# Score products of the second diagonal block: 128 query columns instead of 256

### What does this kernel compute?

```python
q = jnp.concatenate([q_content, q_rope], axis=-1)      # 16 heads, 8 + 32 values each
k = jnp.concatenate([k_content, k_rope], axis=-1)
scores = jnp.einsum('bhqd,bhkd->bhqk', q, k) * scale
causal = jnp.tril(jnp.ones((Tx, Tx), dtype=bool))
scores = jnp.where(causal[None, None], scores, jnp.float32(-jnp.inf))
attn = jax.nn.softmax(scores, axis=-1)
out = jnp.einsum('bhqk,bhkd->bhqd', attn, v)           # Tx = 1024
```

### What does the change do?

In a step of the second diagonal block (`diagonal == 1`) each of the two score products takes query columns 128 to 255 of the chunk and writes columns 128 to 255 of its head's part of the bank. All other steps are as before. Nothing else is changed.

```diff
                 diagonal = j - QB * c
+                seen = slice(max(diagonal, 0) * P, Q)
                 for hh in range(2):
                     h = HG * g + 2 * p + hh
-                    ins = nc.tensor.matmul(ps[:, hh * Q:(hh + 1) * Q], k_stack[j // HB][0:NROW, h, j % HB * P:(j % HB + 1) * P],
-                                           q_stack[c * Q // H][0:NROW, h, c * Q % H:c * Q % H + Q], start=(hh == 0 or diagonal < 0), stop=diagonal < 0)
+                    at = c * Q % H + seen.start
+                    ins = nc.tensor.matmul(ps[:, hh * Q + seen.start:(hh + 1) * Q], k_stack[j // HB][0:NROW, h, j % HB * P:(j % HB + 1) * P],
+                                           q_stack[c * Q // H][0:NROW, h, at:at + Q - seen.start], start=(hh == 0 or diagonal < 0), stop=diagonal < 0)
```

### Where does the old version spend its time?

One profiled execution on the slowest core, in us unless ns is written; L12 is line 12 of the kernel. 1 busy time (PEld: TensorE's weight loads), 2 busy tenths in 40 slices (PEclk: granted clock), 3 DMA queues, 4 the chain that ended last, 5 costly groups with the idle time before them and its releaser, 6 DMA issues. The chain is left out here.

```text
span 294.8 us, 5045 instructions; the slowest of 8 cores (286.8 to 294.8 us)
## 1 busy us (share of the span) xinstructions
PE 256.2 (87%) x1652; PEld 163.0 (55%) x1652; DVE 194.8 (66%) x589; ACT 161.0 (55%) x323; POOL 106.2 (36%) x124
## 2 busy tenths in 40 slices
PE   0798998769799799999999699999999999495696
PEld 0423644335455456667766277766667765273574
DVE  2245699799878878888888337867896771302730
ACT  2154989665436346656656355546877576322412
POOL 3196589994232860642169600000000030000300
PEclk9996999988999799999999699999999999657759
DMA  7440358389570284789100000000000000000001
GB/s 217 128 66 10 62 82 118 62 128 130 70 108 18 85 117 48 111 111 126 53 3 0 1 0 3 1 3 1 2 0 3 1 4 0 2 0 0 0 0 38
DMA packets 6633, 14.11 MB, mean 48 GB/s; under 512 B 1706, under 2 KB 2602, under 8 KB 6602
## 3 DMA queue, kind: packets, MB, share of 16 engines
q0 software_dynamic: 3344, 8.43, 20.6%
q1 hardware_dynamic: 2688, 4.40, 6.8%
q10 hardware_dynamic: 576, 0.97, 1.1%
HBM read 3.95 MB, written 0.26 MB: 14 GB/s over the span
## 5 line engine op out<-in xcount | busy, mean ns | idle before, releaser
L736 ACT ACTIVATE probs<-shared 128x512 f32<-128x512 f32 (+1 forms) x160 | 79.9, 561 | 51.4 <-PE shared L513 19.8
L912 DVE CUSTOM_DVE_ANT_0 shared<-shared,future_strip 128x128 f32<-128x128 f32 (+3 forms) x128 | 61.1, 502 | 16.6 <-PE shared L488 16.1
L508 PE MATMUL shared<-q,k 123*128 123x256 f32 x320 | 60.3, 307 | 3.5 <-DMA q<-m_parts 2.7
L488 PE MATMUL shared<-k,q 121*128 121x512 f32 (+2 forms) x192 | 61.6, 400 | 1.5 <-ACT qkvT L680 0.8
L508 PEld LDWEIGHTS shared<-q,k 123*128 123x128 f32 x320 | 47.4, 191 | 14.9 <-issue 6.8
L915 DVE TENSOR_REDUCE mx<-shared 128x1 f32<-128x512 f32 x64 | 44.0, 687 | 9.3 <-PE shared L488 8.7
L1072 POOL TENSOR_TENSOR rstd<-var_eps,half_neg 128x2 f32<-128x2 f32 (+1 forms) x10 | 8.8, 881 | 97.3 <-DVE var_eps L842 97.3
L533 PE MATMUL acc<-probs,v_all 128*32 128x256 f32 (+1 forms) x640 | 42.5, 370 | 0.7 <-ACT probs L736 0.7
L488 PEld LDWEIGHTS shared<-k,q 121*128 121x128 f32 x192 | 33.0, 194 | 17.6 <-issue 11.0
L533 PEld LDWEIGHTS acc<-probs,v_all 128*32 128x32 f32 x640 | 15.7, 110 | 18.4 <-issue 10.2
L467 PE MATMUL shared<-rope,pick 128*96 128x512 f32 x64 | 21.2, 462 | 4.4 <-DVE rope L894 1.7
(11 more groups left out here) (141 smaller groups left out, 369.4 us busy)
## 6 DMA issues: line engine op xcount, KB each, us to landing
q<-rope POOLq DMA_DIRECT2D x12, 256.0 KB, 5.6
k<-rope POOLq DMA_DIRECT2D x6, 256.0 KB, 7.5
k<-probs POOLq DMA_DIRECT2D x6, 256.0 KB, 6.2
table<-rope_table SPq DMA_DIRECT2D x2, 512.0 KB, 6.1
q<-cont SPq DMA_DIRECT2D x12, 64.0 KB
k<-cont SPq DMA_DIRECT2D x12, 64.0 KB
q<-cont POOLq DMA_DIRECT2D x12, 64.0 KB, 7.3
k<-cont POOLq DMA_DIRECT2D x12, 64.0 KB, 7.2
```

Of the source, the lines that this page charges most:

```text
L488: give(nc.tensor.matmul(ps[:, 0:wide], q_stack[i // HB][0:FLAG_ROW + 1, HG * g + h, i % HB * P:(i % HB + 1) * P], k_stack[kh][0:FLAG_ROW + ...
L508: ins = nc.tensor.matmul(ps[:, hh * Q:(hh + 1) * Q], k_stack[j // HB][0:NROW, h, j % HB * P:(j % HB + 1) * P], q_stack[c * Q // H][0:NROW, ...
L736: freed(nc.scalar.activation(dst, src, ACT.Exp, scale=SCALE), "step", n)
L912: ins = nc.vector.tensor_tensor_reduce(ps, ps, future_strip[:, H - width:H], 1.0, NEVER, ALU.add, ALU.max, accum_out=dst)
```

### How fast was the old version?

| | |
|---|---|
| median of 3 runs | 297.08 us (296.37 to 297.1) |
| profiled execution | 296.84 us |
| its span, slowest core | 294.8 us (cores 286.8 to 294.8) |
| granted TensorE clock, that core | 0.919 |
| TensorE busy | 256.2 us, 87% |
| weight loads | 163.0 us, 55% |
| VectorE busy | 194.8 us, 66% |
| ScalarE busy | 161.0 us, 55% |
| GpSimd busy | 106.2 us, 36% |
| score products (line 508) | 320, 60.3 us busy |
| masks (line 513) | 64, 18.2 us busy |

### Did it help?

New time over old: 1.0088, so slower.

The kernel with the change takes 300.59 us (median of 20 executions, 297.8 to 301.82); the kernel before takes 297.38 us in the same comparison (20 executions). The ratio is 1.0088, interval 1.0064 to 1.0111: slower by 0.9%, about 2.6 us.

What follows compares the result with a forecast made beforehand. The prediction took TensorE to bound the kernel where the change acts. 64 halved score products at 0.035 us each save 2.2 us: 297.1 - 2.2 = 294.9 us, range 293.3 to 304.6 us.

Steps and rivals of the forecast that it cites:

- TensorE bounds the attention, and a halved product saves 0.035 us: Second diagonal steps: TensorE busy every microsecond from 180 to 225 us; 64 score products save an estimated 0.035 us each, 2.2 us.
- The prediction's lower bound: Narrow score products: starts perhaps no closer than the 0.10 us of line 420's 128x32 products, saving 0.02 us each, 1.3 us.
- All of it reaches the end of the attention: Attention: the 2.2 us came off the kernel time in full, though a few tenths may be lost before 135 us.
- Nothing moves behind the attention: After the last values product: no wait, transfer or buffer moves, and the sum had no term there.
- The strongest way to the other side: Narrow score products at the unrounded 32-bit rate: 0.12 us more each, 7.7 us, giving 304.5 us; slower had chance 0.38.

### Why was the prediction wrong?

The prediction was 294.9 us, faster by 2.2 us, with a range of 293.3 to 304.6 us. The kernel took 300.59 us, against 297.38 us before: slower by 0.9%.

The main cause is the granted clock of TensorE behind the attention. Call "the tail" the time from the start of the last values product (which sums up exponentials times values) to the end of a core's span. It took 38.6 us on six of eight cores and 44.7 us on two before, and 43.2 to 44.7 us on seven of eight with the change, with the same instructions. A "low stretch" is a time at the lower clock level, 1.2 of 2.4 GHz.

- **TensorE bounds the attention, and a halved product saves 0.035 us.** Right in size. A step of two narrow products and a mask takes 0.30 us instead of 0.36 us, 0.03 us for each product, 32 x 0.06 = 1.9 us. The prediction's lower bound, 0.10 us a product from eight records of 32 columns, is no floor: a narrow product takes 0.09 us (and those eight records are two for each of four products). The Trainium skill, "TensorE: Matmul & The Clock Gate", section "Back-to-back issue gap", gives about 81 ns for a load and a product of 128 columns in a stream; the trace has 0.09 us.
- **All of it reaches the end of the attention.** Half right. Between two cores with the same low stretches, one of each kernel, the time from the first score product to the last values product was 179.3 us before (68.9 to 248.2) and 178.3 us after (70.0 to 248.3): 1.0 us. Of this 0.7 us are gained behind the low stretch that ends at 167 to 168 us there, where TensorE pauses for only 1.0 to 1.1 us in 80 us. The rest was lost in waits: TensorE's pauses between the same two points grew from 8.8 to 9.6 us.
- **Nothing moves behind the attention.** This is the step that failed. The sum put the part behind the last values product at no change, without a reason; no term stood for its clock. With the change the clock fell there earlier and stayed at 1.2 GHz through the next feed-forward products: on one core eight products and the sixteen behind them take 3.78 and 3.57 us, against 3.78 and 2.05 us before. A gain of 1.0 us ahead was paid with up to 6 us behind. On the slowest core the long tail now comes on top of a late start of it: 254.42 + 44.74 = 299.16 us, where before the cores that came as late as 253.4 us had 38.6 us of tail, and the two with the long tail came at 250 us, 250.06 + 44.72 = 294.78 us.
- **That this is the cause** was shown from both sides. With the change kept and 16 useless products added ahead of the tail the kernel took 296.44 us, against 297.2 us of before in the same comparison; the change alone has 300.59 us against 297.38 us. With the change kept and 51 useless products put into TensorE's pauses in the tail, so that the clock held for 22 us, it took 292.87 us against 297.2 us. With the narrow products in the later or in the earlier half of the query chunks alone it took 297.03 and 298.05 us against 297.6 us, and only one core of eight and none had a tail of 43.2 us or more.
- **The strongest way to the other side was to be a lower rate of narrow products,** 0.24 us each. It is the reason why the range reached the measured time, and that is luck: the side is right and the mechanism wrong, as a narrow product costs 0.09 us, less than a wide one. Its sum was off as well: 297.1 + 7.7 is 304.8 us, not 304.5 us, so the range ended short of its own case. The profile of before held the true way: its eight cores, with the same work, had spans of 286.8 to 294.8 us with clocks of 0.952 to 0.919, and the prediction rested on one core. The granted clock of before from 255 to 270 us was 0.61 on core 0 and 0.77 on core 1.

Why a saving of about 1 us does so much can be read from six traces with 48 cores (before, the change, either half of it, the change with 16 added products, the kernel before with six). Each core has a low stretch near 170 us and then the full clock up to the tail. In all 48 the clock fell next either 81.9 or 85.3 us behind the end of that stretch: 81.9 us where the last values product started 78.8 to 80.1 us behind it, 85.3 us where it started 80.2 us or more behind it. The mean start was 80.4 us before, with two of eight cores on the early side, and 79.5 us with the change, with seven of eight. A small saving thus moves nearly all cores across the same border, and does not average out.

The length of the tail then goes with the distance from the last values product to that fall, and with the time that the tail spends at the lower clock:

| distance | lower clock in the tail | tail | cores |
|---|---|---|---|
| 1.80 to 2.17 us | 13.7 us | 39.1 to 39.3 us | 8 |
| 2.22 to 2.89 us | 23.9 to 27.3 us | 43.2 to 44.7 us | 10 |
| 3.10 to 3.80 us | 17.1 to 17.4 us | 41.0 to 41.2 us | 5 |
| 3.92 to 5.08 us | 10.2 to 10.6 us | 38.4 to 38.6 us | 24 |
| 5.15 us | 20.5 us | 42.7 us | 1 |

Before, the distance was 2.4 us on two cores and 4.3 us or more on six; after, it was 2.2 to 2.9 us on seven. Why 1.9 us is cheap and 2.4 us dear was not tried. It also stays open why the later half alone, with the same 24 narrow products behind the low stretch, put only one core into the dear row.

The first fall of the clock comes 22.2 to 25.7 us after the start of the span in the sixteen cores of the two kernels. The Trainium skill, "TensorE: Matmul & The Clock Gate", section "What's actually happening", says that the hardware's look at activity is free-running and does not start anew with the kernel. The spread of 3.5 us fits this.

A second low stretch, which begins near 80 us and lasts 13.7 or 17.1 us, is on more cores after (5 of 8, against 1 of 8 before). Those cores reach the last values product at 251.7 to 254.4 us, the one with neither this nor another long low stretch at 248.3 us. This goes with the mean start of the last values product not coming forward (251.1 us before, 251.4 us after), and the slowest core after, which reaches the tail last, is one of them. Alone it was not seen to cost: with the earlier half narrow it was on 5 of 8 cores, and the slowest ended at 294.0 us. Whether narrow products make it more frequent stays open: with the earlier half narrow it was on 5, 2 and 4 of 8 cores in three other runs, with it wide on 2 of 8 in two.

### What carries over to other kernels?

Before a saving ahead of a sparse tail is booked, look at the granted clock and the spans of all cores: if cores with equal work differ by 8 us, the clock decides more than the saving. A small change can then be judged only by many executions and by its core spans, not by one sum of durations. Where TensorE's pauses in the tail let the clock fall, useless products in those pauses can bring more (here 1.6% under the kernel before, with the change in place) than fewer columns ahead of it.

### What did the runs show of the hardware that was not expected?

- Added work made both kernels faster: a ratio of 0.9961 (0.9926 to 0.9996) with six more products in the kernel before, and 296.44 us instead of 300.59 us with 16 more in the changed one.
- In 48 cores the clock, full since a low stretch near 170 us, fell either 81.9 or 85.3 us behind its end: the earlier where the last values product, behind which TensorE begins to pause, started within 80.1 us, the later from 80.2 us on.
- Single-pass 32-bit products of 128 columns start 0.09 us apart, those of 256 columns 0.12 us: half the columns save a quarter of the time.
- Two edits neither of which shows a difference alone (ratios 0.9995, 0.9938 to 1.0051, and 0.9998, 0.9930 to 1.0066) together make 1.0088.
